# Unread products among the rounds of a gated delta scan, and its state products in one bank and in another order

### Which function is being tuned?

```python
def step(S, inp):
    q_t, k_t, v_t, g_t, b_t = inp
    S = S * jnp.exp(g_t)[..., None, None]
    kv = jnp.einsum('bhk,bhkv->bhv', k_t, S)
    delta = (v_t - kv) * b_t[..., None]
    S = S + k_t[..., :, None] * delta[..., None, :]
    o = jnp.einsum('bhk,bhkv->bhv', q_t, S)
    return (S, o)
...
x = x + enc
h2 = _layernorm(x, ln2_g, ln2_b)
x_out = jax.nn.gelu(h2 @ W2 + b2, approximate=False) + x
```

### What does the change do?

Both state products now go to one PSUM bank (6) whatever the chunk's number. `give` moves from round c+5 to round c+6, where it stands right ahead of `carry` of the same chunk, and it waits for the state before. Bank 7, free now, takes products that nobody reads: the seven of 512 columns ahead of round 0, one of 256 columns between `joins64` and `joins32` in rounds 0 to 18, and another behind `joins32` in rounds 0 to 4.

```diff
-        APPLY, STATE = (4, 5), (6, 7)
+        APPLY, STATE, UNREAD = (4, 5), 6, 7
...
-            return psum[:, STATE[c % 2], 0:VD]
+            return psum[:, STATE, 0:VD]
...
                 def give(c):
-                    if c >= 2:
-                        pe.wait_ge(S_ready, c - 1)
+                    if c >= 1:
+                        pe.wait_ge(S_ready, c)
...
                     pe.wait_ge(carry_ready, c + 1)
-                    if c >= 1:
-                        pe.wait_ge(S_ready, c)
                     mm(new_state(c), A_[:, c % 2], state(c), start=False, stop=True, skip_group_check=True).then_inc(s_ready, 1)
...
+                def keep_busy(n, w):
+                    for k in range(n):
+                        mm(psum[:, UNREAD, 0:w], M.after[:], flat(gL[:, 0])[:, 0:w], start=True, stop=True)
                 pe.wait_ge(T_stored[0], 32)
-                for n in range(7):
-                    mm(psum[:, STATE[1], :], M.after[:], flat(gL[:, 0]), start=True, stop=True)
+                keep_busy(7, 4 * P)
                 for t in range(TILES + 10):
                     joins64(t - 2, t - 3)
+                    if t < TILES + 3:
+                        keep_busy(1, 2 * P)
                     joins32(t, t - 1)
+                    if t < 5:
+                        keep_busy(1, 2 * P)
                     if some(t - 4):
                         apply(t - 4)
                     if own(t - 5):
                         turn_keys(t - 5)
                     if carried(t - 5):
                         fold(t - 5)
-                        give(t - 5)
                     if carried(t - 6):
+                        give(t - 6)
                         carry(t - 6)
```

### Where does the old version spend its time?

The page is one execution under the profiler, slowest core; times in us unless marked ns, Lnnn a source line. Parts: engine busy times, 40 slices in busy tenths (PEclk is TensorE's granted clock), DMA queues, the critical chain, the costliest instruction groups (busy, mean ns, idle before and its releaser), DMA issues. The chain is left out here.

```text
span 841.4 us, 12427 instructions; the slowest of 8 cores (826.1 to 841.4 us)
## 1 busy us (share of the span) xinstructions
PE 598.8 (71%) x3936; PEld 476.1 (57%) x3936; DVE 494.4 (59%) x1294; ACT 376.3 (45%) x941; POOL 301.6 (36%) x400
## 2 busy tenths in 40 slices
PE   0795789999589445789997444527733899963797
PEld 0674578888567333778886222313311788853575
DVE  3598666777469862335447375675593333244586
ACT  1274566766246101345443434523383333213875
POOL 1375211100169471500330832345438821032540
PEclk9997999999959555999999556657775555585889
DMA  3351001100000011211221100000113120015111
GB/s 89 98 189 38 2 26 37 28 2 1 1 4 3 2 44 51 82 51 51 74 61 32 35 16 0 1 0 12 45 44 88 59 45 2 1 52 149 26 46 42
DMA packets 63826, 34.27 MB, mean 41 GB/s; under 512 B 29450, under 2 KB 59538, under 8 KB 63506
## 3 DMA queue, kind: packets, MB, share of 16 engines
q1 hardware_dynamic: 59172, 28.46, 12.5%
q0 software_dynamic: 2048, 4.20, 1.7%
q10 hardware_dynamic: 2544, 0.83, 0.4%
HBM read 21.88 MB, written 11.58 MB: 40 GB/s over the span
## 5 line engine op out<-in xcount | busy, mean ns | idle before, releaser
L621 DVE TENSOR_TENSOR attn_pTl<-psum,expert_parts 128x512 fp32r<-128x512 f32 x64 | 42.3, 684 | 29.4 <-ACT expert_parts L724 29.4
L1184 POOL DMA_INDIRECT gd_k<-slot_out,kept_slot x32 | 31.4, 983 | 69.3 <-DMA slot_out<-moe_y 43.1
L724 ACT ACTIVATE expert_parts<-psum 128x512 fp32r<-128x512 f32 x64 | 37.2, 602 | 27.9 <-PE psum L793 27.1
L714 ACT ACTIVATE gd_k<-psum,attn_neg_bias 128x512 f32<-128x512 f32 x64 | 43.2, 688 | 14.0 <-DVE attn_neg_bias L615 14.0
L1407 DVE TENSOR_TENSOR moe_hl<-psum,moe_hh 128x512 fp32r<-128x512 f32 x46 | 31.7, 690 | 24.4 <-ACT moe_hh L1590 20.8
L1503 POOL DMA_INDIRECT slot_rows<-gd_k,kept_slot x32 | 31.0, 969 | 41.4 <-DVE moe_y L1416 26.2
L1701 PE MATMUL psum<-expert_parts,moe_hh 128*128 x184 | 45.1, 322 | 0.6 <-DVE moe_hl L1407 0.6
L1590 ACT ACTIVATE moe_hh<-psum 128x512 fp32r<-128x512 f32 x46 | 27.5, 597 | 34.4 <-PE psum L1689 30.5
L481 ACT ACTIVATE mix_side<-psum,mix_coef 128x128 f32<-128x128 f32 x128 | 36.4, 372 | 13.0 <-PE psum L76 13.0
L611 DVE TENSOR_REDUCE attn_chunk_max<-psum 128x1 f32<-128x512 f32 x64 | 41.1, 681 | 1.1 <-PE psum L76 1.1
L1703 PE MATMUL psum<-expert_parts,moe_hl 128*128 x184 | 41.0, 223 | 0.0
(11 more groups left out here) (462 smaller groups left out, 1977.1 us busy)
## 6 DMA issues: line engine op xcount, KB each, us to landing
slot_rows<-mix_nothing SPq DMA_DIRECT2D x2, 1472.0 KB, 11.6
slot_out<-moe_y SPq DMA_DIRECT2D x46, 64.0 KB
moe_xs<-slot_rows SPq DMA_DIRECT2D x10, 256.0 KB
attn_staged<-in_L_ffn_w_dram SPq DMA_DIRECT2D x8, 256.0 KB, 2.7
gd_expert_w<-in_L_ffn_w_dram SPq DMA_DIRECT2D x2, 1024.0 KB, 7.0
gd_expert_w<-in_L_ffn_w_dram SPq DMA_DIRECT2D x8, 256.0 KB, 7.0
ffn_coef_rows<-coef_scratch SPq DMA_DIRECT2D x8, 256.0 KB, 4.9
X<-in_x_dram SPq DMA_DIRECT2D x4, 256.0 KB, 7.6
```

The source lines that it names most:

```text
L621: nc.vector.tensor_tensor(turned(pTl, i, c), four(TB[c % 2]), turned(pTh, i, c).bitcast(F32), ALU.subtract)\
L714: nc.scalar.activation(prob[:, c * 512:(c + 1) * 512], psum[:, c, :], ACT.Exp, bias=nbias[:, i % 2:i % 2 + 1], scale=SCALE, accum_out=rsum ...
L724: nc.scalar.activation(turned(pTh, i, c), four(TB[c % 2]), ACT.Copy).then_inc(ph_ready, 1)
L1184: self.nc.gpsimd.indirect_dma_start(self.gathered[:, t, k, :], None, self.A["slot_out"][h], bass.IndirectOffsetOnAxis(ap=self.kept.slot[:, ...
```

### How long did it take before?

| what | value |
|---|---|
| time, median of 3 runs (lowest to highest) | 843.47 us (841.18 to 848.46) |
| the profiled execution: its own time, span of its slowest core | 843.16 us, 841.4 us |
| spans of the eight cores | 826.1 to 841.4 us |
| mean granted clock of TensorE, by core | 0.790 to 0.799 |
| TensorE matmul busy, of the span | 598.8 us (71%) |
| VectorE, ScalarE, GpSimd busy | 494.4, 376.3, 301.6 us |
| the rounds of the scan, on the slowest core | 652.5 to 755 us |

### Did it help?

The kernel now needs 0.69% more time.

The kernel took 851.27 us (median of 20 runs, 846.21 to 860.37) against 845.46 us before (20 runs): ratio 1.0069, 95% interval 1.0045 to 1.0093. It is slower by about 5.8 us.

The account below looks back on a forecast made before the run. It took TensorE to bound the rounds and the late-block load to bound the gain: 843.5 us less 13 (ten rounds, about 50 us to 37) less 4 (tail of some 8 us halved) gives 827 us, range 819 to 855.

Parts of the forecast that it names:

- TensorE bounds the rounds: Scan rounds: TensorE busy for all of 690 to 700 us at clock 0.50, VectorE and ScalarE for a third.
- The early rounds win nothing, since the late blocks arrive no sooner: Rounds before 8: going faster only lengthens round 8's wait, until 679.64 us, for blocks GpSimd and the queue prepare.
- The clock falls in the wait: Round 8: TensorE's clock falls again while it waits for the late blocks; no separate size given.
- The clock rises within two rounds: Behind round 8's wait: a 256-column product close ahead of an apply raises the clock; two rounds at 5.9 us first.
- Once up, it holds: Rounds behind the rise: the clock stays up, giving eight rounds at 3.1 us.
- A round at 2.4 GHz takes 3.1 us, the product 0.85 us at 1.2 GHz: Rounds behind the wait: 5.09 / 2 + 0.43, about 3.0 us, with latencies 3.1; product 0.85 us at 1.2 GHz.
- The 0.1 us that it allowed for latencies: Round at 2.4 GHz: allowance raising the estimate from about 3.0 to 3.1 us.
- Moving the state's products costs nothing: State's products in the rounds: moving them adds no work; the state they wait for is ready a round earlier.
- The rival that the prediction named: Behind the wait: no clock rise, ten rounds pay 0.85 us each, 852 us; slower by over 1% had chance 0.25.

### Why was the prediction wrong?

The main cause of the outcome: in round 8 of the scan TensorE stands idle for some 4 us until a DMA has brought the late blocks, the inverted blocks of chunks 8 to 15. The clock falls there to 1.2 GHz, and one unread product per round does not bring it back. On seven of eight cores it stayed there until the 32-wide joins were over, in round 17 or 18, and each round between cost 6.24 us instead of 5.09. With the unread products in rounds 0 to 8 alone the kernel took the time of before (ratio 1.001). With five more unread products, of 512 columns, in the place of the idle time it took 827.5 us against 843.5, ratio 0.9815. With the late blocks left out, and the wait with them, it took 821.43 us, ratio 0.9743, and the clock didn't fall.

The prediction was 827 us: the clock falls in the wait, rises again within two rounds behind it and holds, and the rounds then take 3.1 us. Its steps one by one:

- **TensorE bounds the rounds.** Right: it is busy for 50.00 of 50 us behind the wait, and each product there lengthens its round.
- **The early rounds win nothing, since the late blocks arrive no sooner.** Right. The clock was held at 1.00 through them, and on core 2 the fold, a product near the end of each round, came 2.5 us earlier in round 7, but only 0.7 us earlier in round 8, behind the wait. The kernel with products in rounds 0 to 8 alone wasn't faster.
- **The clock falls in the wait.** Right: 1.00 ahead of it, 0.50 behind. The Trainium skill ("TensorE: Matmul & The Clock Gate", HAM oscillation) tells the same of a kernel whose products wait for a DMA in each tile of its loop: every tile then starts at the lower clock. Here the trace agrees, with a wait of 4.03 us for a DMA and a granted clock of 0.50 behind it.
- **The clock rises within two rounds.** This is the step that failed. On seven cores about eight rounds went by at 0.50 with the unread product in each. The eighth core rose after some 20 us of equal rounds, so a rise is possible, but nothing in a round makes it sure. The step was read from a rise at the end of the scan, on core 3 before the change, which followed two 256-column products and an apply. That was not enough to name them as its cause: on core 7 of the same execution the clock was up from 718 us, and the first 256-column product of the rounds came at 721.22 us. With the new order and single bank alone, the clock of one core rose from 0.50 (660.70 to 667.90 us) to 1.00 (668.00 to 674.80 us) among rounds that have no unread product at all. So it isn't shown that the product had a part even in the eighth core's rise. What decides when the clock rises stays open.
- **Once up, it holds.** Right: in all eight cores of the two kernels without the idle time, the clock stayed at 1.00 for as long as the joins lasted.
- **A round at 2.4 GHz takes 3.1 us, the product 0.85 us at 1.2 GHz.** Both too small. The round takes 3.65 us and the product adds 1.15 us (6.24 - 5.09). The prediction halved the round of 5.09 us to 2.55, where a round without the product at 2.4 GHz took 3.02 us on the one core that shows it. And it put the product at 0.43 us, half of its 0.85 from start to start among other wide products, where it adds 0.63 us (3.65 - 3.02). The 0.1 us that it allowed for latencies has no run behind it.
- **Moving the state's products costs nothing.** Right: ratio 0.9999 with that alone.

The rival that the prediction named, no rise behind the wait and 852 us, is what happened, and the mechanism it gave is the right one. That its 852 us lie so near the measured 851.27 us is partly luck. It added 8.5 us to a median of 3 runs, 843.5 us; measured are 5.8 us on top of a median of 20 runs, 845.46 us. Two errors in the 8.5 us work against each other: a product costs 1.15 us a round and not 0.85, and the clock rises earlier at the end of the joins, which gives back 3.8 us on core 2.

### What carries over to other kernels?

Where the clock was down, products that nobody reads were plain work at the lower clock, 1.15 us a round here. Where the clock was up ahead of a wait, they won nothing (ratio 1.001 with them alone), as the wait was still there. Look for the idle stretch that brings the clock down and fill that first: five products in the place of a wait turned a loss of 0.7% into a gain of 1.9%. Whether the one product per round is still needed then wasn't tried. And don't take a rise seen behind one mix of work for the effect of that mix before you have looked at the other cores of the same trace.

### What did the runs show of the hardware that was not expected?

A TensorE that shows as fully busy doesn't thereby get its full clock: 50 us of rounds with no idle time ran at 0.50, and the same instructions ran at 1.00 where the engine came to them at 1.00.

The same round took 6.24 us at 1.2 GHz and 3.65 us at 2.4 GHz, a factor of 1.71 and not 2. The Trainium skill ("TensorE: Matmul & The Clock Gate", Terms) puts the loss at the time spent throttled times the share of the clock withheld. By that rule the estimate for the round at 2.4 GHz would be 3.12 us; the measurement decides. Without the unread product the round took 5.09 us and, on the one core that shows it at 2.4 GHz, 3.02 us, a factor of 1.69. Which part of a round of narrow products doesn't shorten with the clock wasn't taken apart here.

An unread 256-column product added 1.15 us to a round at 1.2 GHz, while a 256-column product behind the joins, in the kernel before, took 0.85 us from its start to the next one's, 734.42 to 735.27 us. Its place between the 64-wide and the 32-wide joins is the difference in the program; that this is the reason wasn't tried.

Whether rounds without any unread product would hold the clock through the scan, if they came to it at 2.4 GHz with no wait, wasn't tried either. One core shows a piece of it: with the new order and single bank alone, its rounds ran at 1.00 for 6.80 us, TensorE busy all the time, until the wait for the late blocks.
